# One-tensor variance steps, an output bias moved to ScalarE and combined rows, and an early silu table

### Which function is being tuned?

```python
# layer 0; _layer_norm is over tokens and features together, one mean and variance for each batch
scale, shift = (h @ Wsc + bsc)[:, None, :], (h @ Wsh + bsh)[:, None, :]
out = silu(scale * _layer_norm(x, gamma, beta) + shift)
out = out @ W_in + b_in
out = silu(scale * _layer_norm(out, gamma, beta) + shift)
x1 = out @ W_out + b_out + x
# layer 1; the batch's condition c is 0, 1 or 2
out_nr  = gelu(x1 @ w1_nr + b1_nr) @ w2_nr + b2_nr
out_tsr = gelu(x1 @ w1_tsr + b1_tsr) @ w2_tsr + b2_tsr
out_sr  = gelu(gelu(x1 @ w1_sr + b1_sr) @ w2_sr + b2_sr) @ w3_sr + b3_sr
y = x1 + (out_nr, out_tsr, out_sr)[c]
x2 = layernorm_per_token(y) * gamma + beta
# layer 2 starts with layernorm_per_token(x2) * (1 + scale2) + shift2, then attention of 16 heads
# with a bias and a mask, and a feed-forward layer; layer 3 rotates groups of four features
```

### What was edited?

The variance steps that worked on 128x1 columns take their two further operands as scalars of `tensor_scalar` and read one tensor. The last normalisation of a batch is written into x1's tile instead of y's, so the wait on the earlier batch's output moves from Y to X1. GpSimd no longer forms x + b_out; ScalarE adds b_out when it copies the transposed x1, now in two pieces, and the rows of the three second biases are summed with b_out once at the start, so that the sum behind layer 1 still contains it. The reload of x now waits for x1. ScalarE runs a two-column silu on a spare tile ahead of the wait for the first normalisation of each batch. One more small transfer brings b_out as columns.

```diff
-NVEC = _at
+VEC["b_out"] = _at
+NVEC = _at + DC
...
-        load(vec_rows[:, :], a["vec_rows"], vecs_in)
+        load(vec_rows[0:VEC["b_out"], :], a["vec_rows"], vecs_in)
+        load(vec_rows[VEC["b_out"]:NVEC, :],
+             a["rows"][ROWS["b_out"] * D:(ROWS["b_out"] + 1) * D].rearrange("(c p) -> c p", p=P), vecs_in)
...
-            pe.wait_ge(vecs_in, 16)
+            pe.wait_ge(vecs_in, 32)
...
-    z = [tile[:, :, :] for tile in y]
     x2 = xs = xb
-    x1 = per_lane("a_x1", [P, TC, D])
+    z = x1 = per_lane("a_x1", [P, TC, D])
...
-                wait_apart(sp, s["xb"], b + (l + 1 - LANES_A))
+                wait_apart(sp, s["x1"], b + (l + 1 - LANES_A))
                 load_x(sp, a, t, b + l, l)
...
+        def silu_table():
+            act.activation(t["spare"][:, :], t["halves"][:, :], ACT.Silu)
...
                 j = 0 if st_ == SILU0 else 1
+                if b == 0 and j == 0:
+                    act.wait_ge(start.fills, 2)
+                if j == 0:
+                    silu_table()
                 wait_apart(act, s[f"v{j}"], n)
                 silu(l, b, f"s{j}")
             elif st_ == Y:
                 act.wait_ge(s["y_mm"], n)
-                if i:
-                    act.wait_ge(s["x3"], n - LANES_A)
...
             elif st_ == X1_COPY:
                 act.wait_ge(s["x1T"], n)
-                act.activation(f[l][:, 0:DC, :].rearrange("p c s -> p (c s)"), bank(l, XT),
-                               ACT.Copy).then_inc(s["x1_copy"], 1)
+                for c in range(DC):
+                    last = act.activation(f[l][:, c, :], bank(l, XT)[:, c * S:(c + 1) * S], ACT.Identity,
+                                          bias=vecs[:, VEC["b_out"] + c:VEC["b_out"] + c + 1])
+                last.then_inc(s["x1_copy"], 1)
...
-                dve.scalar_tensor_tensor(st[l][:, j, 1:2], st[l][:, j, 0:1], st[l][:, j, 0:1],
-                                         st[l][:, j, 1:2], ALU.mult, ALU.add).then_inc(s[f"in{j}"], 1)
+                dve.tensor_scalar(st[l][:, j, 1:2], st[l][:, j, 0:1], st[l][:, j, 0:1], st[l][:, j, 1:2],
+                                  ALU.mult, ALU.add).then_inc(s[f"in{j}"], 1)
...
-                dve.scalar_tensor_tensor(st[l][:, j, 4:5], st[l][:, j, 2:3], st[l][:, j, 2:3], st[l][:, j, 3:4],
-                                         ALU.mult, ALU.subtract).then_inc(own[l], 1)
+                dve.tensor_scalar(st[l][:, j, 4:5], st[l][:, j, 2:3], st[l][:, j, 2:3], st[l][:, j, 3:4],
+                                  ALU.mult, ALU.subtract).then_inc(own[l], 1)
...
                 dve.wait_ge(s["out0_mm"], n)
-                dve.wait_ge(s["xb"], n)
-                dve.tensor_tensor(flat(x1[l]), bank(l, Z), flat(xb[l]), ALU.add).then_inc(s["x1"], 1)
+                if i:
+                    dve.wait_ge(s["x3"], n - LANES_A)
+                dve.wait_ge(x_in[l], 16 * i + 16)
+                dve.tensor_tensor(flat(x1[l]), bank(l, Z), flat(x[l]), ALU.add).then_inc(s["x1"], 1)
...
             if st_ == X_BIAS:
-                pool.wait_ge(x_in[l], 16 * i + 16)
                 if b == 0:
                     pool.wait_ge(start.rows_in, 16)
-                    pool.wait_ge(start.fills, 2)
-                if i:
-                    pool.wait_ge(s["t2"], n - LANES_A)
-                pool.tensor_tensor(xb[l][:, :, :], x[l][:, :, :], row("b_out"), ALU.add).then_inc(s["xb"], 1)
+                    for way in range(3):
+                        at = ROWS[OUTER[way][1]]
+                        last = pool.tensor_tensor(rows[:, at, :], rows[:, at, :], rows[:, ROWS["b_out"], :], ALU.add)
+                    last.then_inc(s["both"], 1)
+                    pool.wait_ge(s["both"], 1)
```

More of the change, by code:

```diff
@@ L119, in build_program @@
             halves=sb("halves", [P, 2]),
+            spare=sb("spare", [P, 2]),
         )
@@ L669, in first_layers @@
         "ve2", "t1", "ve3", "t2",
-        "xb", "rstd0", "rstd1", "xb2", "rstd2", "x2", "rstd3", "t2s", "x3")}
+        "both", "rstd0", "rstd1", "xb2", "rstd2", "x2", "rstd3", "t2s", "x3")}
     own, OWN = [sem(f"a_vector_own{l}") for l in range(LANES_A)], 10
```

### What does the profiler show before the change?

How to read it: one execution, slowest core, us unless ns; L and a number is a source line. 1 busy time by engine, 2 the same in 40 slices (tenths; PEclk the granted TensorE clock), 3 DMA queues, 4 the chain that set the end, 5 groups by cost and what they waited for, 6 DMA issues and landing times. The chain is left out here.

```text
span 873.3 us, 21646 instructions
## 1 busy us (share of the span) xinstructions
PE 785.2 (90%) x7349; PEld 679.5 (78%) x7349; DVE 666.9 (76%) x2218; ACT 582.3 (67%) x1250; POOL 637.1 (73%) x533
## 2 busy tenths in 40 slices
PE   5769879787977999999999999999994999999996
PEld 5558667666766788878788788878773999999996
DVE  2577997999889999999899799989884455555541
ACT  1146555545546888888898788888782676676661
POOL 1154667677777999999999999999951455666553
PEclk9999989988997999999999999999996999999999
DMA  8525111110113655565655466565600000000000
GB/s 272 174 87 164 50 49 26 50 26 26 26 49 97 209 183 180 193 196 168 203 158 185 161 197 195 167 200 167 194 2 0 2 24 24 24 24 24 24 25 24
DMA packets 90777, 92.85 MB, mean 106 GB/s; under 512 B 7532, under 2 KB 86292, under 8 KB 90548
## 3 DMA queue, kind: packets, MB, share of 16 engines
q1 hardware_dynamic: 88948, 88.41, 32.2%
q10 hardware_dynamic: 1728, 3.15, 1.4%
HBM read 87.32 MB, written 4.23 MB: 105 GB/s over the span
## 5 line engine op out<-in xcount | busy, mean ns | idle before, releaser
L1540 POOL TENSOR_TENSOR b_bias<-b_bias,b_mask_sum 128x1024 f32<-128x1024 f32 (+1 forms) x134 | 304.5, 2303 | 1.3
L1341 ACT ACTIVATE b_prob<-b_prob,b_lowest 128x256 f32<-128x256 f32 x512 | 227.7, 503 | 19.5 <-DVE b_lowest L1438 18.4
L1438 DVE CUSTOM_DVE_ANT_0 b_prob<-ps,b_bias 128x256 f32<-128x256 f32 x512 | 193.3, 418 | 24.8 <-PE ps L1235 16.0
L1250 PE MATMUL ps<-ident,b_prob 128*128 128x128 f32 x1024 | 142.9, 281 | 7.7 <-ACT b_prob L1341 4.4
L1250 PEld LDWEIGHTS ps<-ident,b_prob 128*128 128x128 f32 x1024 | 115.6, 144 | 22.8 <-issue 11.5
L1448 DVE COPY b_pT<-ps 128x512 f32<-128x512 f32 x128 | 87.3, 682 | 1.3 <-PE ps L1250 0.9
L1350 ACT ACTIVATE b_pT<-ps 128x512 f32<-128x512 f32 x128 | 75.5, 590 | 17.5 <-PE ps L1250 17.3
L526 PE MATMUL ps<-c_h_part,w_ff 128*128 128x256 f32 x256 | 73.8, 288 | 0.8 <-DVE c_h_part L1724 0.8
L528 PE MATMUL ps<-c_h_part,w_ff 128*128 128x256 f32 x256 | 72.9, 285 | 0.0
L527 PE MATMUL ps<-c_h_part,w_ff 128*128 128x256 f32 x256 | 72.8, 284 | 0.0
L526 PE MATMUL ps<-w_ff,c_act_part 128*128 128x256 f32 x256 | 72.6, 284 | 0.0
(11 more groups left out here) (195 smaller groups left out, 2127.4 us busy)
## 6 DMA issues: line engine op xcount, KB each, us to landing
b_bias<-in_fside_Bx16xSxS SPq DMA_DIRECT2D x64, 1024.0 KB, 5.4
x_lane<-in_x SPq DMA_DIRECT2D x16, 256.0 KB, 2.8
out<-c_rot SPq DMA_DIRECT2D x16, 256.0 KB, 2.1
a_ada<-ada_scratch ACTq DMA_DIRECT2D x12, 256.0 KB, 3.2
b_ff_raw<-in_ff SPq DMA_DIRECT2D x8, 256.0 KB, 5.9
rows<-in_rows SPq DMA_DIRECT2D x1, 1152.0 KB, 7.3
p_w<-in_L_cond_W SPq DMA_DIRECT2D x1, 1024.0 KB, 7.7
w_sr_w<-in_sr_w SPq DMA_DIRECT2D x2, 512.0 KB, 8.9
```

What stands on the lines that cost most here:

```text
L1250: last = pe.transpose(ps[:, T_BANK + x % 2, j * P:(j + 1) * P], prob[:, x % NP_, j * P:(j + 1) * P], t["ident"][:, :])
L1341: act.activation(prob[:, r, j * S:(j + 1) * S], prob[:, r, j * S:(j + 1) * S], ACT.Exp, bias=lowest[:, r, j:j + 1], scale=-1.0).then_inc(e ...
L1438: dve.tensor_tensor_reduce(prob[:, r, j * S:(j + 1) * S], ps[:, S_BANK + e, j * S:(j + 1) * S], bias[y % BURSTS][:, 2 * e + j, :], -1.0, 3 ...
L1540: done = pool.tensor_tensor(part, part, mask_sum[b % LANES][:, c:c + 1, :].to_broadcast([P, n, S]), ALU.add)
```

### How long did it take before?

| | before |
|---|---|
| time, median of 3 runs | 875.78 us (874.21 to 876.12) |
| profiled execution, its own time | 875.08 us |
| its span | 873.3 us |
| TensorE busy in the span | 785.2 us (90%) |
| VectorE | 666.9 us (76%) |
| ScalarE | 582.3 us (67%) |
| GpSimd | 637.1 us (73%) |

### What was predicted before the run?

VectorE was taken to pace the first stage, TensorE close behind, then GpSimd the attention. Of 18 us of VectorE at stake about 10 us would be kept, giving 865.5 us, range 858 to 873.

### What happened to the run time?

New time over old: 0.9883, so faster.

The changed kernel takes 864.82 us (median of 4 runs, 862.52 to 867.1) against 875.0 us before (median of 4, 874.21 to 876.12). The ratio is 0.9883, with a 95% interval of 0.9853 to 0.9913: 1.2% faster, about 10 us.

The account below looks back on a forecast made before the run.

Parts of the forecast that it names:

- VectorE sets the pace of the first stage: First stage, roughly the first 270 us: VectorE busy 54.66 of 60 us; its gain reaches the end almost whole.
- 18 us of VectorE are at stake: Two variance steps, 32 of each, fall from 463 and 399 ns to 147, removing 18 us of VectorE.
- Somewhat more than half of the stake is kept: First stage: waits move and TensorE, 52 of 60 us busy, limits the gain; about 10 of 18 us kept.
- The sum of 10 us: Whole kernel: of the 18 us at stake about 10 us are kept, giving 865.5 us.
- The sixteen GpSimd additions are part of what is waited for: First stage: the bias additions leave GpSimd, removing 20.7 us of what VectorE's held steps wait for.
- The early table shortens a chain with slack: ScalarE, first stage: early silu table takes 1.28 us out of the way of fourteen activations; the engine idled before them.
- The way to the other side, 880 us: First stage: VectorE waits later for TensorE, longer copy delays each batch about 0.3 us, 5 us total; slower 0.06.

### Why was the prediction right?

The kernel became 1.2% faster, 864.82 us where 865.5 was forecast, in the range of 858 to 873. **The main cause is the two small variance steps.** As two-tensor instructions on one column they were held while GpSimd ran an instruction of its own: 25 of the 64 took over 0.4 us, up to 1.29, where the shortest took 0.20, and each of these ended within 0.03 us after a GpSimd instruction did. As one-tensor instructions they take 0.26 to 0.28 us, whatever GpSimd does. With only these steps put back as they were, the changed kernel took 870.85 us, 0.9952 of the kernel before instead of 0.9883: 0.7% of the 1.2%. They are the largest part and not the whole: the other parts without them gave 0.5% (0.993 to 0.9973), and the steps by themselves gave 0.4% (872.0 us against 874.27), since most of what they freed then became waiting.

The Trainium skill, "SBUF — State Buffer", section "SBUF: two separate sides", has VectorE and GpSimd share a port pair as an exclusive lock, which a VectorE operation takes with two SBUF inputs (against a GpSimd operation that reads SBUF) or in a two-port mode, and the loser stands until the other's instruction is through. The trace agrees: 1.29 us on one column beside an addition of 1.26 us, and never over 0.28 us with one tensor and two scalar columns.

Point by point:

- *VectorE sets the pace of the first stage, and what is gained there comes through.* Held: the last step of that stage starts at 265.6 us instead of 275.9, and the remaining span is 595.1 us instead of 597.4. The kernels tried scatter there from 595.1 to 597.9, so those 2.3 us are put down to nothing. VectorE isn't alone in it, though: with the steps changed alone it did 6.6 us less work in the groups concerned, and the same start moved by 1.1 us.
- *18 us of VectorE are at stake, because the steps would fall to the 147 ns of their neighbour.* This term was mis-sized. They fell to 272 ns, and all 64 of them together from 25.7 to 17.4 us, so the stake was 8.3 us, less than half of what was forecast. The neighbour has two constants; these steps read two more columns as scalars. By the median the old form was quicker (232 and 219 ns against 273): the new one wins only because it is never held.
- *Somewhat more than half of the stake is kept, because waits move and TensorE, busy 52 of 60 us, allows little more than a tenth of the stage.* A tenth of a stage of 270 us is 27 us, more than the stake, so this takes nothing away. Waits do move: with the steps changed alone 8.4 us went, 1.8 us came back on the two-tensor steps behind them, and 5.5 us came back as waits for ScalarE and TensorE. In the full change about 6 us of the 8.3 came through to the time.
- *The sum of 10 us.* It came out right by luck in part. The stake was put at more than double and then nearly halved, while the steps brought about 6 us and the other parts, for which the sum has no term, the remaining 4.
- *The sixteen GpSimd additions are part of what is waited for.* True, and small: only two of the 25 held steps stood behind one of them. With them put back the two-tensor steps took 3.1 us more, and the kernel 866.65 us (0.9903), a difference within the intervals.
- *The early table shortens a chain with slack.* Right: without it the kernel took 863.37 us (0.9869), no more than with it.
- *What the forecast did not see.* It left out the write of the last normalisation into x1's tile. With the variance steps alone, VectorE came early to the statistics of y and waited for ScalarE's copy of y in ten places, 4.0 us, because the copy waited for GpSimd to have written an earlier batch's output. With the old tile put back in the changed kernel that wait was 4.3 us and the time 868.11 us. So this part lets the saving through. Its price is about 0.3% by the medians, and the intervals (0.9889 to 0.994 against 0.9853 to 0.9913) do not quite part. Steps and tile without the rest gave 869.17 us (0.9939), half of the gain; which of the remaining parts carries the other half stays open.
- *The way to the other side, 880 us: the longer copy ahead of the hidden product delays each batch.* Not seen: the stage became shorter. The split copy was not run by itself, and its own price stays open.

A higher granted clock of TensorE does not account for the gain. Its mean over the span varies from execution to execution, and at the same mean of 0.966 one execution of the kernel before took 872.86 us and one of the changed kernel 862.52.

### What carries over to other kernels?

Where two engines hold each other up, look at the longest case and not at the size of the work: an instruction on 128x1 with a minimum of 204 ns and a maximum of 1295 is waiting inside its own busy time, and the list of waits does not show it. Such a step is worth a form that is not held, even one that is slower undisturbed, here by a fifth to a quarter of the median. Then look for the next wait on the engine that became early; here it was a buffer shared by two stages, and a tile that was free at that time removed it.

### What did the runs show of the hardware that was not expected?

- A one-tensor step on 128x1 with two scalar columns takes 263 to 275 ns in all 64 cases, against 131 to 158 ns for one with two constants. The two forms differ in the two scalar operands, from memory or constant, and by 0.12 us; why it is so much was not tried.
- One tensor does not always escape the hold: the step that adds a constant to 128x2 has a median of 160 ns and a maximum of 865 before, 161 and 870 after, and the longest ends 0.03 us after a GpSimd addition, while the one-tensor steps on 128x1 never passed 275. What tells the two apart was not tried.
